# A four-layer kernel on one core: the input loaded ahead of attention's weights, zero products around the first convolution, table products between pairs of tiles, the kernels' low parts on VectorE

## The chip, the core and the metric

One core of a Trainium2 chip runs the kernel. The metric is the device time of one execution in microseconds (us), taken as the median of several runs. The kernel drives five queues by hand: TensorE (PE; its weight loads are listed as PEld), VectorE (DVE), ScalarE (ACT), GpSimd (POOL) and SyncE (SP), which issues most of the transfers. Every engine works through its own list in order, and waits on named semaphores.

## What is computed

The input x has 64 batches of 32 channels and 512 positions. Four layers add to it in turn, each the product of a conditioning step with a feed-forward step:

```python
x = x + ffn0(cond0(x))   # cond0: grouped convolution, 9 taps, plus a context bias; ffn0: W_org plus 8 experts (lora_down, lora_up),
                         #        mixed by a softmax over the mean of the tokens
x = x + ffn1(cond1(x))   # cond1: out = agg_w[b] @ x + agg_b[b], agg_w = softmax(mlp(embedding)) over 8 kernels; ffn1: top 16 of 64 experts
x = x + ffn2(cond2(x))   # cond2: as cond0; ffn2: W, b and a low-rank term with a mask over 8 experts
x = x + ffn3(cond3(x))   # cond3: as cond1; ffn3: W, bias and 16 low-rank updates
```

The small two-layer networks (gelu, gelu, softmax) that weigh the kernels of cond1 and cond3 depend on the embedding alone, and are computed once, at the start. So are the router tables: products of two weight matrices that the later layers use as one (lora_keys with Wq for layer 0, keys with Wq_w for layer 1, LiMEs with A for layer 2).

## The kernel before

x stays in on-chip memory as 16 tiles of 128 rows by 512 (a tile is four batches), in four groups of four tiles. A layer runs over the groups: a convolution or a mixing product per group, DVE's additions and 32x32 transposes that turn it, a split of the float32 result y into a rounded high part (ACT) and the remainder, the low part (DVE or GpSimd), and then products with a weight matrix split in the same way. `mm3` (L1187) makes the three products high x high, high x low and low x high, which the profile shows at L1189, L1190 and L1191. One such product is 128x128 times 128x512.

The change is in the prologue, the stretch up to the loop over the groups of layer 0. Its order before, engine by engine:

- **SP** (L267): the first convolution's weights (`stage`), four transfers of `xf` (the first group of x, with room for the borders), `raw_org` (the weights W_org, named worg), two transfers of `setup` and `setup32` (tables' factors), the kernels, the second convolution's weights, lora_dn, lora_up, then x itself, and the second group's `xf`.
- **ACT** (L370): issues the first part of `setup` (embedding, context weights and the attention network's weights, columns 0 to S_WQ0) and the constants `cst`. Then `gelu(0)`, worg's high parts (`raw_hi`, L400) with `gelu(1)` between them, the first half of y's high parts (`first_y_hi`, L390), attention's Exp, the copies out of the table products, the kernels' high parts (L454), the second half of y, and lora_dn's high parts.
- **POOL** (L621): four transfers of `fside`; the kernels' low parts (L649 to L654, by `lo`, L632), lora_up's low parts (`up_lo`), then the low parts of h (`h_lo`).
- **DVE** (L693): memsets, the convolution's weights, the context bias `ctx_b`; then the first half of y: four additions (`first_y`, L785), four transposes (`first_turn`, L793), worg's low parts (`org_lo`, L806) in turn with y's (`first_y_lo`, L800); attention's maxima; the second half of y; lora_dn's low parts, row sums, `softmax0` for the experts of layer 0 (L746 to L750), the attention weights (L850, L853), their low part (L857), and the experts' multiplication (`experts0`, L757).
- **PE** (L1183): ten products of zeros (L1282), 64 context products (L1292), `hidden(0)` (L1300), the first convolution (`conv`, L1200), `hidden(1)`, two zero products (`zeros(KEEP_UP)`, L1321), attention's four pairs of small products (L1344, L1345), `tables(0)` to `tables(2)` (L1307, L1310, L1313, into bank 7), then worg's products for tiles 0 and 1 in four phases r (`first_from_y`), then the same for tiles 2 and 3. After these come four parts of `h0_part` (products with lora_dn), with `scores0` after the first, the attention's transposes (L1380) and the experts' coefficients after the second, the bias products (L1391) and the kernels' mixing (`mix_kernels`, L1370) after the third. `up0_and_next` (products with lora_up, and the next group's convolution) follows.

PE's order is written out by hand; a wait in it holds up all that follows. The head of the worg stage:

```python
            for part in range(3):
                tables(part)

            for r in range(R):
                pe.wait_ge(s["org_lo"], r + 1)
                for t in range(2):
                    first_from_y(t, r)
```

Of the kernel before, what the change touches and what calls it, by code (L numbers as in the profile page):

```python
# [25 lines left out]
ALU = mybir.AluOpType  # L26
ACT = mybir.ActivationFunctionType
# [22 lines left out]
KEEP_UP = 2  # L50
# [18 lines left out]
def build(nc, t_in, out, scratch, scratch_agg, scratch_bias):  # L69
    ctx = ExitStack()  # L70
    with ctx:
# [135 lines left out]
        NAMES = """cst_in setup_in setup2_in kernels_in conv0_in conv2_in org_in dn_in up_in x_in stage_in w2s_in  # L207
# [60 lines left out]
        def _(sp):  # L268
# [102 lines left out]
        def _(act):  # L371
# [3 lines left out]
            act.dma_start(setup[:, 0:S_WQ0], t_in["setup"][:, 0:S_WQ0]).then_inc(s["setup_in"], 16)  # L375
            act.dma_start(cst[:, :], t_in["cst"]).then_inc(s["cst_in"], 16)
# [69 lines left out]
            copy(slices[:, :, ZS:ZS + E2], pb[7][:, R * E0:R * (E0 + E2)].rearrange("p (r e) -> p r e", r=R), ACT.Copy)\  # L446
                .then_inc(s["delta_slice_sb"], 1)
            act.wait_ge(s["kq1_zero"], 1)
            copy(KQ1[:, :, 0:E1], pb[7][:, 64:64 + R * E1].rearrange("p (r e) -> p r e", r=R), ACT.Copy).then_inc(s["kq1_hi"], 1)
# [5 lines left out]
            for r in range(R):  # L455
                first_y_hi(r, 1)
            act.wait_ge(s["dn_in"], 16)
            for c in range(4):
                raw_hi(1, raw_dn, c)
# [162 lines left out]
        def _(pool):  # L622
# [71 lines left out]
        def _(dve):  # L694
# [124 lines left out]

            first_y_half(0)  # L820
            org_lo(0)
            first_y_lo(0, 0)
# [9 lines left out]
            tt(KQ1[:, :, E1:2 * E1], pb[7][:, 64:64 + R * E1].rearrange("p (r e) -> p r e", r=R), KQ1[:, :, 0:E1].bitcast(F32),  # L832
               ALU.subtract).then_inc(s["kq1_lo"], 1)
# [8 lines left out]
            slices_f = setup[:, S_SLICE:S_ALL].rearrange("p (r e) -> p r e", r=R)  # L842
            tt(SL[:, :, Z2:2 * Z2], slices_f[:, :, 0:Z2], SL[:, :, 0:Z2].bitcast(F32), ALU.subtract).then_inc(s["slice_w_lo"], 1)
            tt(SL[:, :, 2 * Z2:2 * Z2 + 2 * E2], slices_f[:, :, ZS:SLICES], SL[:, :, ZS:SLICES].bitcast(F32),
               ALU.subtract).then_inc(s["slice_w_lo"], 1)
            softmax0(0)
            dve.wait_ge(s["att_zero"], 1)
            for j in range(2):
# [916 lines left out]
```

## Time and profile before

| | |
|---|---|
| median of 3 runs | 429.37 us (427.82 to 429.48) |
| the profiled execution, its own time | 431.75 us |
| its span, first to last instruction | 429.8 us |
| mean granted clock of TensorE, share of full | 0.987 |
| busy share PE, PEld, DVE, ACT, POOL | 97%, 74%, 62%, 29%, 18% |
| data moved | 33.18 MB, mean 77 GB/s |

The profile is of one execution; its durations are those of that execution, and its own time is its span with about 2 us around it. "Busy" for PE counts overlapping products as one stretch, so that 97% doesn't say how fast they ran; the granted clock says that (1.00 is 2.4 GHz, 0.50 is 1.2 GHz).

### The profile page before, as it was taken

Reading aid. Unit: us, or ns where it says so; the run is one execution under the profiler, and the core shown is the slowest. Engines: PE = TensorE matmul, PEld = TensorE weight load, DVE = VectorE, ACT = ScalarE, POOL = GpSimd, SP = SyncE. Lnnn points to the kernel's source line nnn. Section 1 sums busy time; section 2 is a strip of 40 time slices with the busy share of each in tenths; the row PEclk is TensorE's granted clock in tenths of the full one; section 3 lists DMA queues with packets and bytes.
Section 4 is the critical chain, followed back from the end, with each engine's and each line's share of the span. In section 5 each row is a group of like instructions: output and inputs, shape, how many; then the busy total and the mean of one; then the engine's idle time right before and its main releaser. Section 6 shows DMA issues by size and latency. Waiting matters only on the chain.

```text
span 429.8 us, 8831 instructions
## 1 busy us (share of the span) xinstructions
PE 418.6 (97%) x3540; PEld 318.7 (74%) x3540; DVE 266.8 (62%) x582; ACT 123.9 (29%) x298; POOL 75.7 (18%) x67
## 2 busy tenths in 40 slices
PE   6999899999999999999999999999999999999996
PEld 4787667868777888888888888776756567677785
DVE  4884465139127414768766767685869987777771
ACT  1552430122032014315232252220424333353250
POOL 2053520240051024010100101000000144044040
PEclk9779999999999999999999999999999999999999
DMA  8993235013001000002102015058330000021222
GB/s 272 317 381 80 45 81 146 2 38 110 0 0 49 0 2 26 2 1 75 51 26 89 10 50 170 3 172 286 100 99 2 2 0 4 0 75 51 99 75 98
DMA packets 31731, 33.18 MB, mean 77 GB/s; under 512 B 5814, under 2 KB 22582, under 8 KB 31160
## 3 DMA queue, kind: packets, MB, share of 16 engines
q1 hardware_dynamic: 31280, 32.11, 23.7%
q8 instruction: 26, 0.43, 0.4%
q10 hardware_dynamic: 288, 0.57, 0.4%
q14 instruction: 9, 0.07, 0.1%
q0 software_dynamic: 128, 0.00, 0.0%
HBM read 23.76 MB, written 8.91 MB: 76 GB/s over the span
## 4 chain that ended last, share of the span: by engine, by line
PE 87%; DVE 4%; DMA 3%; ACT 3%; SPq 1%; issue 1%; DVEq 0%; ACTq 0%
PE bank L1189 23%; PE bank L1191 22%; PE bank L1190 22%; PE bank L1200 6%; PE bank L1429 3%; DMA setup<-in_setup 2%; PE bank L1571 2%; PE bank L1449 2%; ACT F L534 1%; DVE y_lo L907 1%; PE bank L1516 1%; DMA xf<-scratch_x 1%; PE bank L1458 1%; PE bank L1459 1%; PE bank L1517 1%
## 5 line engine op out<-in xcount | busy, mean ns | idle before, releaser
L1189 PE MATMUL bank<-wa_hi,y_hi 128*128 128x512 f32 x192 | 78.5, 409 | 0.0
L1190 PE MATMUL bank<-wa_lo,y_hi 128*128 128x512 f32 x192 | 75.8, 395 | 0.0
L1191 PE MATMUL bank<-wa_hi,y_lo 128*128 128x512 f32 x192 | 75.6, 394 | 0.0
L1189 PEld LDWEIGHTS bank<-wa_hi,y_hi 128*128 128x128 f32 x192 | 36.5, 190 | 14.4 <-issue 4.6
L1191 PEld LDWEIGHTS bank<-wa_hi,y_lo 128*128 128x128 f32 x192 | 36.6, 191 | 8.0
L1190 PEld LDWEIGHTS bank<-wa_lo,y_hi 128*128 128x128 f32 x192 | 36.7, 191 | 7.3 <-issue 0.2
L741 DVE TENSOR_TENSOR x<-bank,x 128x512 f32<-128x512 f32 (+1 forms) x48 | 31.9, 676 | 9.1 <-PE bank L1191 9.0
L632 POOL TENSOR_TENSOR st_lo<-F,st_hi 128x512 fp32r<-128x512 f32 x16 | 20.6, 1289 | 85.4 <-ACT st_hi L415 83.7
L715 DVE TENSOR_TENSOR F<-bank,ctx_b 128x512 f32<-128x512 f32 x28 | 17.4, 683 | 26.4 <-PE bank L1200 26.4
L757 DVE TENSOR_TENSOR F<-bank,coef 128x512 f32<-128x512 f32 x16 | 10.9, 690 | 36.8 <-PE bank L1191 36.7
L534 ACT ACTIVATE F<-bank,bias_t 128x128 f32<-128x128 f32 x80 | 21.5, 393 | 32.2 <-PE bank L1429 30.1
L1200 PE MATMUL bank<-xf,conv 32*32 32x512 f32 x768 | 27.6, 604 | 2.3 <-DMA xf<-in_x 1.8
L384 ACT ACTIVATE y_hi<-y_all 128x512 fp32r<-128x512 f32 x28 | 15.4, 619 | 45.6 <-DVE y_all L722 45.6
L682 POOL TENSOR_TENSOR x<-x,bias 128x512 f32 (+1 forms) x16 | 20.1, 1291 | 40.1 <-PE bank L1429 40.1
L1189 PE MATMUL bank<-wa_hi,st_hi 128*128 128x512 f32 x64 | 25.5, 398 | 0.9 <-ACT agg_out L475 0.9
L1189 PE MATMUL bank<-y_hi,wa_hi 128*128 128x512 f32 x64 | 25.6, 401 | 0.2 <-ACT bias_t L480 0.2
L1189 PE MATMUL bank<-wb_hi,y_hi 128*128 128x512 f32 x64 | 25.6, 401 | 0.0
L1189 PE MATMUL bank<-wb_hi,st_hi 128*128 128x512 f32 x64 | 25.5, 398 | 0.0
L1191 PE MATMUL bank<-wb_hi,y_lo 128*128 128x512 f32 x64 | 25.1, 392 | 0.0
L1190 PE MATMUL bank<-y_lo,wa_hi 128*128 128x512 f32 x64 | 25.0, 391 | 0.0
L1191 PE MATMUL bank<-wb_hi,st_lo 128*128 128x512 f32 x64 | 25.0, 391 | 0.0
L1190 PE MATMUL bank<-wb_lo,y_hi 128*128 128x512 f32 x64 | 25.0, 390 | 0.0
(200 smaller groups left out, 748.6 us busy)
## 6 DMA issues: line engine op xcount, KB each, us to landing
xf<-in_x SPq DMA_DIRECT2D x16, 256.0 KB, 5.4
x<-in_x SPq DMA_DIRECT2D x4, 1024.0 KB, 17.8
scratch_x<-x SPq DMA_DIRECT2D x16, 256.0 KB, 2.1
xf<-scratch_x SPq DMA_DIRECT2D x16, 256.0 KB, 3.8
out_x<-x SPq DMA_DIRECT2D x16, 256.0 KB, 2.1
x<-in_worg SPq DMA_DIRECT2D x1, 1024.0 KB, 8.4
raw_dn<-in_lora_dn SPq DMA_DIRECT2D x1, 1024.0 KB, 12.3
raw_up<-in_lora_up SPq DMA_DIRECT2D x1, 1024.0 KB, 14.4
```

Of the source, the lines that this page charges most:

```text
L384: copy(y_hi[:, r, :], y_all[:, r, :], ACT.Copy).then_inc(s["y_hi"], 1)
L534: last = copy(F[:, b, t * P:(t + 1) * P], pb[b][:, t * P:(t + 1) * P], ACT.Identity, bias=bias_t[:, layer // 2, batch:batch + 1])
L632: return nc.gpsimd.tensor_tensor(dst, v, hi.bitcast(F32), ALU.subtract)
L682: nc.gpsimd.tensor_tensor(x_tile(i, t), x_tile(i, t), bias3[:, :], ALU.add).then_inc(s["bias3_added"], 1)
L715: tt(F[:, j].rearrange("p (n m) -> p n m", n=GB), pb[j][:, :].rearrange("p (n m) -> p n m", n=GB), ctx_b[:, layer // 2, j, bass.ds(i * GB, ...
L741: tt(xt, pb[4 + t][:, :], xt, ALU.add).then_inc(s["x_new"], 1)
L757: tt(F[:, c].rearrange("p (b o) -> p b o", b=GB), pb[(c + 2) % 4][:, :].rearrange("p (b o) -> p b o", b=GB), coef[:, c, :].unsqueeze(2).br ...
L1189: mm(out, lh, rh, start=first, stop=False, skip_group_check=True)
L1190: mm(out, lh, rl, start=False, stop=False, skip_group_check=True)
L1191: return mm(out, ll, rh, start=False, stop=last, skip_group_check=True)
L1200: last = mm(pb[j][32 * q:32 * q + 32, :].rearrange("p (t b m) -> p t b m", t=G, b=TB), w[rows, d, :], xf[rows, :, :, d + 32 * q:d + 32 * q ...
L1429: last = mm(pb[b][32 * q:32 * q + 32, t * P:(t + 1) * P].rearrange("p (r m) -> p r m", r=R), agg[rows, i * G + t, :], x[rows, i * G + t, : ...
```

## The change

Transfers: ACT issues only the columns up to S_MW of `setup` (embedding and context weights). The attention network's weights (S_MW to S_WQ0) and the constants `cst` are issued by SP, behind `xf` and ahead of worg. PE: six zero products stand where `hidden(0)` stood, ahead of the convolution; `hidden(0)` runs behind the convolution, and five zero products follow each of `hidden(0)` and `hidden(1)`. Attention's products are placed after the second phase of worg for tiles 0 and 1; `tables(0)` after the fourth, and `tables(1)` and `tables(2)` after tiles 2 and 3. The tables go to bank 0 in place of bank 7. ACT's and DVE's lists follow that order, DVE waits for attention after all four phases of the first half, and the attention weights are computed ahead of `softmax0`. The kernels' low parts go from GpSimd to DVE, one ahead of the tables' low parts and three behind `softmax0`.

```diff
-KEEP_UP = 2
+KEEP_UP = 5
...
@@ sync
             for t in range(G):
                 sp.dma_start(xf[:, t, :, 1:M + 1], xh_dram[t]).then_inc(s["xf_in"], 16)
+            sp.dma_start(setup[:, S_MW:S_WQ0], t_in["setup"][:, S_MW:S_WQ0]).then_inc(s["mw_in"], 16)
+            sp.dma_start(cst[:, :], t_in["cst"]).then_inc(s["cst_in"], 16)
             sp.dma_start(raw_org, t_in["worg"]).then_inc(s["org_in"], 16)
...
@@ scalar
-            act.dma_start(setup[:, 0:S_WQ0], t_in["setup"][:, 0:S_WQ0]).then_inc(s["setup_in"], 16)
-            act.dma_start(cst[:, :], t_in["cst"]).then_inc(s["cst_in"], 16)
+            act.dma_start(setup[:, 0:S_MW], t_in["setup"][:, 0:S_MW]).then_inc(s["setup_in"], 16)
...
             act.wait_ge(s["cst_in"], 16)
-            gelu(0)
             act.wait_ge(s["org_in"], 16)
             raw_hi(0, raw_org, 0)
-            raw_hi(0, raw_org, 1)
-            gelu(1)
-            raw_hi(0, raw_org, 2)
-            raw_hi(0, raw_org, 3)
+            gelu(0)
+            for c in range(1, 4):
+                raw_hi(0, raw_org, c)
             for r in range(R):
                 first_y_hi(r, 0)
+            gelu(1)
...
-            act.wait_ge(s["tables_ps"], 3)
-            copy(kq0[:, :, :], pb[7][:, 0:R * E0].rearrange("p (r e) -> p r e", r=R), ACT.Copy,
-                 scale=1.0 / (S * float(P) ** 0.5)).then_inc(s["kq0_sb"], 1)
-            slices = setup[:, S_SLICE:S_ALL].rearrange("p (r e) -> p r e", r=R)
...
-            act.wait_ge(s["kernels_in"], 48)
-            for j in range(2):
-                for h in range(2):
-                    copy(kern_r[:, j, h * D:(h + 1) * D], kernels[:, j, h * D:(h + 1) * D], ACT.Copy).then_inc(s["kern_hi"], 1)
             for r in range(R):
                 first_y_hi(r, 1)
             act.wait_ge(s["dn_in"], 16)
             for c in range(4):
                 raw_hi(1, raw_dn, c)
+            act.wait_ge(s["tables_ps"], 1)
+            copy(kq0[:, :, :], pb[0][:, 0:R * E0].rearrange("p (r e) -> p r e", r=R), ACT.Copy,
+                 scale=1.0 / (S * float(P) ** 0.5)).then_inc(s["kq0_sb"], 1)
+
+            act.wait_ge(s["kernels_in"], 48)
+            for j in range(2):
+                for h in range(2):
+                    copy(kern_r[:, j, h * D:(h + 1) * D], kernels[:, j, h * D:(h + 1) * D], ACT.Copy).then_inc(s["kern_hi"], 1)
+            act.wait_ge(s["tables_ps"], 3)
...
@@ gpsimd
-            for j in range(2):
-                for h in range(2):
-                    pool.wait_ge(s["kern_hi"], 2 * j + h + 1)
-                    part = slice(h * D, (h + 1) * D)
-                    lo(kern_r[64:KS, j, part], kernels[64:KS, j, part], kern_r[64:KS, j, part]).then_inc(s["kern_lo"], 1)
-            pool.wait_ge(s["kern_lo"], 4)
...
@@ vector
+            def kern_lo(j, h):
+
+                dve.wait_ge(s["kern_hi"], 2 * j + h + 1)
+                part = slice(h * D, (h + 1) * D)
+                tt(kern_r[64:KS, j, part], kernels[64:KS, j, part], kern_r[64:KS, j, part].bitcast(F32), ALU.subtract)\
+                    .then_inc(s["kern_lo"], 1)
+
             first_y_half(0)
-            org_lo(0)
-            first_y_lo(0, 0)
+            for r in range(R):
+                org_lo(r)
+                first_y_lo(r, 0)
             dve.wait_ge(s["att_ps"], 1)
...
-            for r in range(1, R):
-                org_lo(r)
-                first_y_lo(r, 0)
             first_y_half(1)
-            dve.wait_ge(s["kq1_hi"], 1)
...
             for r in range(R):
                 sum_rows(r)
-            dve.wait_ge(s["slice_w_hi"], 2)
-            dve.wait_ge(s["sl_zero"], 1)
...
-            softmax0(0)
             dve.wait_ge(s["att_zero"], 1)
...
+            kern_lo(0, 0)
+            dve.wait_ge(s["kq1_hi"], 1)
...
+            dve.wait_ge(s["slice_w_hi"], 2)
+            dve.wait_ge(s["sl_zero"], 1)
...
+            softmax0(0)
+            for j, h in ((0, 1), (1, 0), (1, 1)):
+                kern_lo(j, h)
             dve.wait_ge(s["attT_sb"], 1)
...
@@ tensor
-            hidden(0)
+            zeros(6)
             pe.wait_ge(s["conv_w"], CG)
             pe.wait_ge(s["border_set"], 1)
             pe.wait_ge(s["xf_in"], xf_bytes(0, 0))
             conv(0, 0)
+            pe.wait_ge(s["mw_in"], 16)
+            hidden(0)
+            zeros(KEEP_UP)
             pe.wait_ge(s["hid_sb"], 2)
             hidden(1)
             zeros(KEEP_UP)
...
             for r in range(R):
                 pe.wait_ge(s["org_lo"], r + 1)
                 for t in range(2):
                     first_from_y(t, r)
+                if r == 1:
+                    attention()
+            pe.wait_ge(s["setup2_in"], 32)
+            pe.wait_ge(s["y_f"], 1)
+            tables(0)
             pe.wait_ge(s["att_max"], 2)
             pe.wait_ge(s["att_exp"], 2)
-            pe.wait_ge(s["kq0_sb"], 1)
-            pe.wait_ge(s["delta_slice_sb"], 1)
-            pe.wait_ge(s["kq1_lo"], 1)
+            pe.wait_ge(s["ctx_ready"], 1)
             for r in range(R):
                 for t in range(2, G):
                     first_from_y(t, r)
+            pe.wait_ge(s["kq0_sb"], 1)
+            tables(1)
+            tables(2)
...
             h0_part(0)
+            pe.wait_ge(s["delta_slice_sb"], 1)
+            pe.wait_ge(s["kq1_lo"], 1)
             scores0(0)
```

`attention()` holds the wait for `hid_sb` and the four pairs of products that stood ahead of `tables(0)` before.

## Rows read from the trace of the kernel before

**Rows 1.** Page, part 4: shares of the chain that ended last.

```profile
PE 87%; DVE 4%; DMA 3%; ACT 3%; SPq 1%; issue 1%; DVEq 0%; ACTq 0%
```

**Rows 2.** Stretches: start:end, length, busy per engine, clock, DMA, GB/s.

```profile
7.00:8.00 1.00, 0.62 (x7) 0.48 (x4) 0.00 (x0) 0.28 (x2) 0.00 (x0) 1.00 1.30 289
15.00:16.00 1.00, 0.30 (x2) 0.30 (x2) 1.00 (x3) 0.49 (x3) 0.00 (x0) 0.80 0.98 229
16.00:17.00 1.00, 1.00 (x6) 1.00 (x6) 1.00 (x5) 0.98 (x4) 0.00 (x0) 0.50 0.94 343
25.00:26.00 1.00, 1.00 (x4) 0.76 (x4) 1.00 (x2) 1.00 (x4) 1.00 (x1) 0.58 1.05 387
```

**Rows 3.** Timeline of TensorE: start, length, what, idle before.

```profile
9.43 3.44 PE L1200 MATMUL bank<-xf,conv 32*32 32x512 f32 x96 [1.81 <-DMA xf<-in_x]
...
14.11 0.25 PE L1344 MATMUL bank<-cst,hid 128*64 128x8 f32 x2
...
14.71 0.28 PE L1345 MATMUL bank<-cst,ones 1*64 1x8 f32 x2
15.70 1.88 PE L1307 MATMUL bank<-cst,setup 128*128 128x8 f32 x8 [0.71 <-DMA setup<-in_setup]
...
21.11 0.80 PE L1189 MATMUL bank<-wa_hi,y_hi 128*128 128x512 f32 x1
...
41.37 0.30 PE L1380 MATMUL bank<-cst,att 64*72 64x64 f32 x2 [0.91 <-DVE att L853]
```

**Rows 4.** Chain of waits, 20 to 46 us: start, length, what.

```profile
22.76 0.43 PE bank L1189
...
28.16 0.23 PE bank L1191
...
37.22 0.30 PE bank L1225 x8
```

**Rows 5.** Timeline of TensorE's weight loads, 6 to 24 us.

```profile
6.96 0.52 PEld L1300 LDWEIGHTS bank<-setup 128*128 128x128 f32 x4
...
15.70 1.78 PEld L1307 LDWEIGHTS bank<-cst,setup 128*128 128x128 f32 x8 [0.81 <-DMA setup<-in_setup]
```

**Rows 6.** Transfers, whole run: issuer, KB each, us to landing.

```profile
setup<-in_setup ACTq DMA_DIRECT2D x1, 416.0 KB, 4.0
...
cst<-in_cst ACTq DMA_DIRECT2D x1, 140.0 KB, 5.5
```

**Rows 7.** Timeline of DVE, 12 to 17 us.

```profile
12.77 1.42 DVE L785 TENSOR_TENSOR F<-bank,ctx_b 128x256 f32<-128x256 f32 x4 [3.05 <-PE bank L1200]
...
15.44 0.65 DVE L806 TENSOR_TENSOR wa_lo<-x,wa_hi 128x512 fp32r<-128x512 f32 x1
16.01 0.41 DVE L800 TENSOR_TENSOR y_lo<-y_all,y_hi 128x256 fp32r<-128x256 f32 x1
```

**Rows 8.** Timeline of ACT, 11 to 17 us.

```profile
11.81 1.15 ACT L400 ACTIVATE wa_hi<-x 128x512 fp32r<-128x512 f32 x2 [3.57 <-DMA x<-in_worg]
13.49 0.52 ACT L396 ACTIVATE hid<-bank,cst 128x64 f32<-128x64 f32 x2 [0.53 <-PE bank L1300]
...
15.55 1.34 ACT L390 ACTIVATE y_hi<-y_all 128x256 fp32r<-128x256 f32 x4 [0.51 <-DVE y_all L793]
```

**Rows 9.** Timeline of DVE, 24 to 44 us.

```profile
24.17 4.26 DVE L800 TENSOR_TENSOR y_lo<-y_all,y_hi 128x256 fp32r<-128x256 f32 x4 [1.82 <-ACT y_hi L390]
...
38.30 0.47 DVE L750 TENSOR_SCALAR sc_p<-sc_e,sc_r 16x512 f32<-16x512 f32 x1
...
38.92 2.38 DVE L853 TENSOR_SCALAR att<-att_e,att_r 64x24 f32<-64x24 f32 x2
...
43.94 1.29 DVE L757 TENSOR_TENSOR F<-bank,coef 128x512 f32<-128x512 f32 x2
```

**Rows 10.** Timeline of POOL, 20 to 45 us.

```profile
22.44 5.37 POOL L632 TENSOR_TENSOR kern_r<-kernels,kern_r 8x512 fp32r<-8x512 f32 x4 [18.79 <-ACT kern_r L454]
38.75 5.01 POOL L632 TENSOR_TENSOR wa_lo<-raw_up,wa_hi 128x512 fp32r<-128x512 f32 x4 [10.94 <-ACT wa_hi L400]
```

More of the change, by code:

```diff
@@ L204, in build @@
         pb = [ctx.enter_context(nc.psum_tensor(f"bank{i}", [P, D], F32)) for i in range(8)]
-        NAMES = """cst_in setup_in setup2_in kernels_in conv0_in conv2_in org_in dn_in up_in x_in stage_in w2s_in
+        NAMES = """cst_in mw_in setup_in setup2_in kernels_in conv0_in conv2_in org_in dn_in up_in x_in stage_in w2s_in
             agg_stored agg_in out_done spill_done b3_in
@@ L459, in _ @@
                 raw_hi(1, raw_dn, c)
+            act.wait_ge(s["tables_ps"], 1)
[6 more added lines that the diff above has]
+            act.wait_ge(s["tables_ps"], 3)
+            slices = setup[:, S_SLICE:S_ALL].rearrange("p (r e) -> p r e", r=R)
+            copy(slices[:, :, ZS:ZS + E2], pb[0][:, R * E0:R * (E0 + E2)].rearrange("p (r e) -> p r e", r=R), ACT.Copy)\
+                .then_inc(s["delta_slice_sb"], 1)
+            act.wait_ge(s["kq1_zero"], 1)
+            copy(KQ1[:, :, 0:E1], pb[0][:, 64:64 + R * E1].rearrange("p (r e) -> p r e", r=R), ACT.Copy).then_inc(s["kq1_hi"], 1)
             act.wait_ge(s["delta_slice_sb"], 1)
@@ L839, in _ @@
                 sum_rows(r)
-            dve.wait_ge(s["slice_w_hi"], 2)
-            dve.wait_ge(s["sl_zero"], 1)
[L842 to L845, printed above, removed]
-            softmax0(0)
             dve.wait_ge(s["att_zero"], 1)
@@ L854, in _ @@
                    att_r[:, j:j + 1], None, ALU.mult).then_inc(s["att_ready"], 1)
+            kern_lo(0, 0)
+            dve.wait_ge(s["kq1_hi"], 1)
+            tt(KQ1[:, :, E1:2 * E1], pb[0][:, 64:64 + R * E1].rearrange("p (r e) -> p r e", r=R), KQ1[:, :, 0:E1].bitcast(F32),
+               ALU.subtract).then_inc(s["kq1_lo"], 1)
+            dve.wait_ge(s["slice_w_hi"], 2)
+            dve.wait_ge(s["sl_zero"], 1)
+            slices_f = setup[:, S_SLICE:S_ALL].rearrange("p (r e) -> p r e", r=R)
+            tt(SL[:, :, Z2:2 * Z2], slices_f[:, :, 0:Z2], SL[:, :, 0:Z2].bitcast(F32), ALU.subtract).then_inc(s["slice_w_lo"], 1)
+            tt(SL[:, :, 2 * Z2:2 * Z2 + 2 * E2], slices_f[:, :, ZS:SLICES], SL[:, :, ZS:SLICES].bitcast(F32),
+               ALU.subtract).then_inc(s["slice_w_lo"], 1)
+            softmax0(0)
+            for j, h in ((0, 1), (1, 0), (1, 1)):
+                kern_lo(j, h)
             dve.wait_ge(s["attT_sb"], 1)
@@ L1306, in tables @@
                     if part == 0:
-                        last = mm(pb[7][:, r * E0:(r + 1) * E0], setup[:, S_WQ0 + r * M:S_WQ0 + (r + 1) * M], cst[:, C_KEYS0:C_KEYS0 + E0],
+                        last = mm(pb[0][:, r * E0:(r + 1) * E0], setup[:, S_WQ0 + r * M:S_WQ0 + (r + 1) * M], cst[:, C_KEYS0:C_KEYS0 + E0],
                                   start=(r == 0), stop=True, skip_group_check=True)
                     elif part == 1:
-                        last = mm(pb[7][:, 32 + r * E2:32 + (r + 1) * E2], setup32[:, T_A2T + r * M:T_A2T + (r + 1) * M],
+                        last = mm(pb[0][:, 32 + r * E2:32 + (r + 1) * E2], setup32[:, T_A2T + r * M:T_A2T + (r + 1) * M],
                                   setup32[:, T_LIMEST:T_LIMEST + E2], start=False, stop=True, skip_group_check=True)
                     else:
-                        last = mm(pb[7][:, 64 + r * E1:64 + (r + 1) * E1], setup32[0:16, T_WQ1 + r * M:T_WQ1 + (r + 1) * M],
+                        last = mm(pb[0][:, 64 + r * E1:64 + (r + 1) * E1], setup32[0:16, T_WQ1 + r * M:T_WQ1 + (r + 1) * M],
                                   setup32[0:16, T_KEYS1:T_KEYS1 + E1], start=False, stop=True, skip_group_check=True)
@@ L1337, in first_from_y, with attention @@
                     worg[0][:, r, :], worg[1][:, r, :], r == 0, False)
-            pe.wait_ge(s["cst_in"], 16)
-            pe.wait_ge(s["hid_sb"], 4)
-            pe.wait_ge(s["ones_set"], 1)
-            for j in range(2):
-                att_ps = pb[6][0:B, 4 * B + j * K1:4 * B + (j + 1) * K1]
-                mm(att_ps, hid[:, j, 1, :], cst[:, C_MW2 + j * K1:C_MW2 + (j + 1) * K1], start=(j == 0), stop=False, skip_group_check=True)
-                last = mm(att_ps, ones[0:1, 0:B], cst[0:1, C_MB2 + j * K1:C_MB2 + (j + 1) * K1], start=False, stop=True, skip_group_check=True)
-            last.then_inc(s["att_ps"], 1)
-            pe.wait_ge(s["setup2_in"], 32)
-            pe.wait_ge(s["ctx_ready"], 1)
-            for part in range(3):
-                tables(part)
+            def attention():
+                pe.wait_ge(s["cst_in"], 16)
+                pe.wait_ge(s["hid_sb"], 4)
+                pe.wait_ge(s["ones_set"], 1)
+                for j in range(2):
+                    att_ps = pb[6][0:B, 4 * B + j * K1:4 * B + (j + 1) * K1]
+                    mm(att_ps, hid[:, j, 1, :], cst[:, C_MW2 + j * K1:C_MW2 + (j + 1) * K1], start=(j == 0), stop=False, skip_group_check=True)
+                    last = mm(att_ps, ones[0:1, 0:B], cst[0:1, C_MB2 + j * K1:C_MB2 + (j + 1) * K1], start=False, stop=True, skip_group_check=True)
+                last.then_inc(s["att_ps"], 1)
             for r in range(R):
```

6 lines of the change are left out of this document (removed).

## The prediction

> **What bounds the kernel now.** I read the page's chain first [rows 1]: TensorE holds 87% of the chain that ended last, so a microsecond counts where TensorE waits or runs slowly. The table of one-microsecond stretches [rows 2] shows where that is. The granted clock is 1.00 (2.4 GHz), falls in the stretch 15 to 16 (mean 0.80, so at about 15.6 us), stays at 0.50 (1.2 GHz), and is back at about 25.84 (mean 0.58 in 25 to 26). Ahead of the fall TensorE had idled from 7.62 to 9.43 [rows 3] and had then run the convolution, two zero products and small ones. The timeline of TensorE [rows 3] fills in the rest: the 24 table products run from 15.70 to 21.11, and only then does the first product with worg start. In the chain [rows 4] a product of 512 columns takes 0.43 us at the low clock and 0.23 at the high one. From 25.84 on the products follow each other closely up to the scores, which end at 37.52 [rows 4]. I call that time S; everything behind it hangs on S.
>
> **The ledger from 15.7 to S, before.** Tables 5.4 us (15.70 to 21.11). 48 products with worg at 0.23 would be 11.0; 4.73 us of them (21.11 to 25.84) run at half speed, which costs half of that, 2.4, so some 13.3. Then 12 products for h's first part (2.8) and the scores (0.3). Sum 21.8, as is 37.52 - 15.70.
>
> **The front of the prologue, after.** Six zero products follow the context products at 6.96, where the first hidden layer stands now. That layer's weight loads are 0.13 apart (0.52 for four), against 0.22 at clock 0.50 (1.78 for eight) [rows 5], so the clock is high there: 6 x 0.23 = 1.4, and the convolution can start at 8.4. Its input must have landed: before, TensorE waited for it until 9.43 [rows 3], behind 416 + 140 KB of ACT's queue [rows 6]. Of these 160 KB stay ahead of it, and the other 396 KB at 289 GB/s [rows 2] are 1.4 us: 8.0. So the zero products set 8.4. Then two chains run to the first product. DVE's began 3.34 behind the convolution's start; additions and transposes took 2.67 (12.77 to 15.44), worg's low part and y's 1.0 [rows 7]: 8.4 + 3.3 + 2.7 + 1.0 = 15.4. ACT's begins when worg lands, 11.8 [rows 8]: four conversions at 0.58, one pair of gelus 0.52, and 0.46 + 0.41 for y's high and low parts [rows 7, 8]: 15.5. SP issues two more transfers ahead of worg, but in all the same bytes go ahead of it as before, so I leave it at 11.8; the other end is the 396 KB on top, 1.4 later. I take **15.7 for the first product** (bounds 15.3 and 17.0), against 21.11. The two hidden layers (0.6 each) and their ten zero products (2.3) fit between the convolution's end at 11.8 and 15.7.
>
> **The ledger after.** Attention's eight small products come between (0.9, as 14.11 to 14.99 before) [rows 3]. The tables run at the high clock, at 0.13 each as the hidden layer's loads: 24 x 0.13 = 3.1 (other end 5.4, as before). 48 products 11.0, h's first part and scores 3.1. A new wait: DVE waits for attention ahead of the second half of y, with its eight operations behind that wait and ACT's y conversions behind its Exp. Attention ends at 15.7 + 12 x 0.23 + 0.9 = 19.4; two tiny reductions (at most sc_p's 0.47 [rows 9]), additions 1.42, transposes about as much, conversion and low part 0.9: 23.6. TensorE gets there at 19.4 + 12 x 0.23 + 1.0 (first tables) = 23.2: 0.4 of waiting. The second tables wait for kq0, behind four y conversions (1.34) and four of lora_dn (2.3) on ACT [rows 8]: 22.7 + 1.3 + 2.3 + 0.2 = 26.5; TensorE arrives at 29.1, so that is hidden. The setup transfer (15.70) is wanted at 22: hidden. Sum 0.9 + 3.1 + 11.0 + 3.1 + 0.4 = 18.5 against 21.8: **S is 3.3 us earlier.** Both begin dense work at 15.7, so the gain is the clock's: about 2.3 on the tables and 2.3 on the products, less attention and waiting.
>
> **Behind S.** Before, TensorE idled 0.9 us for attention's weights (0.91 ahead of 41.37 [rows 3]): two DVE operations of 64x24 took 2.38 there [rows 9] beside GpSimd's operations on lora_up [rows 10]. That work is now done ahead. But three of the kernels' low parts take its place on DVE, with attention's low part and the experts' multiplication behind them, while GpSimd runs the same four operations. What that costs shows in the second half of y: four of DVE's took 4.26 beside GpSimd's kernel parts, 0.41 each without [rows 7, 9, 10]; each waits for a GpSimd operation. Bounds for one of the kernels' low parts: 0.65 alone [rows 7], and 1.25 + 0.55 when both alternate. By the nearest row, 1.1 to 1.4, three of them and attention's part end with GpSimd's fourth, near S + 6.8; before, the experts started at 43.94 [rows 9], S + 6.4. So the 0.9 is not kept and some 0.4 is lost, since the kernels' mixing, the bias copy and h's last part wait for the experts. The first kernel part and the tables' low parts lie under h's products. GpSimd is freed of 5.37 us [rows 10] for which nobody waited.
>
> 3.3 - 0.4 is **2.9 us**. From there on the order is the same and the transfers are released by these events, so it carries to the end. The profiled execution took 431.75 us (span 429.8 and 1.95 around it), which would become 428.8. The median of the runs is 429.37, 2.4 below it; I take the same 2.9 from the median: 426.5. That difference warns that the low stretch may be shorter in other runs.
>
> The Trainium skill, page "SBUF — State Buffer", section "SBUF: two separate sides", says that VectorE and GpSimd share a port pair under an exclusive lock: whichever starts first holds it for its whole instruction. By it GpSimd's operations would wait too, and the gain would be rival 1's 1.6 in place of 2.9; the rows show DVE held back, but GpSimd's operations only 0.09 longer (1.34 against 1.25).
>
> **Rivals.**
> 1. DVE and GpSimd alternate, each waiting for the other, and GpSimd comes first. It is a near tie: sc_p ends at 38.77 [rows 9], lora_up's first starts at 38.75 [rows 10]. Four of 1.25 and three of 0.55 in between end at S + 7.9, the experts start at S + 8.1, 1.7 later than before instead of 0.4: 427.8. For it: the kernels' parts have 512 columns (0.65 alone) where y's had 256 (0.41), so GpSimd's small growth there need not hold here; against it: that growth. Chance 0.23.
> 2. The clock falls at 15.6 all the same and comes back as long behind the first product as before (4.73 us): 2.4 lost, 428.9. For it: TensorE still idles between 11.8 and 15.7. Against: sixteen zero products stand where two stood. Chance 0.17.
> 3. Slower: the clock falls there and stays low as long as before, 10.24 us (15.60 to 25.84). Half of that, 5.1, is lost in products that ran at the high clock in the forecast: 2.9 - 5.1 = -2.2, 431.6. The point from which it decides is 21.4: with the clock at 0.50 for longer than 5.8 us, more is lost than gained. Against it: before, half of the low stretch held tables, not full products. Chance 0.07.
> 4. DVE is not held back, and the 0.9 is kept too: 3.3 + 0.9 = 4.2, 425.2. For it, only that GpSimd's first may start later; against it, all rows beside a GpSimd operation. Chance 0.08.
> 5. The change does not do what it says: the clock is still low at 7, the six products take 2.6 and the convolution starts at 9.6, later than before. 1.2 is lost: 427.7. Against: the loads at 6.96 are at the high level. Chance 0.03.
>
> The forecast has 0.42, with its own bounds of 425.4 (tables and waits at their least, first product at 15.3) to 428.0 (worg's bytes late).
>
> **How the numbers follow.** A measurement of this kernel tells 0.5%, 2.15 us, from no change: below 427.2 is faster. That is most of the forecast (0.37), rival 4, and what of rivals 1, 2 and 5 comes out better than worked out (0.09): 0.54. Above 431.5 is half of rival 3 and a rest for what I don't see: 0.08. What remains, 0.38, lies within. The range takes the forecast, rivals 4, 1 and 5, and half of rival 2: 424.8 to 428.9.
>
> **What would show it.** Right: a granted clock of 1.00 from 8 to 40 us; the first product with worg near 15.7, and 0.23 apart; the 24 tables in some 3.1 us; the scores' end near 34.2; no low part of y's second half above 0.5 us; the kernels' low parts on DVE at 1.1 to 1.8 beside GpSimd. Wrong: a 0.50 in any stretch from 10 to 30, a first product later than 17, or experts later than S + 7.5.

## The result, and the profile after

The changed kernel takes **432.82 us** (median of 5, 432.49 to 434.06) against 429.37 (5 runs, 427.60 to 430.13) on the same chip: ratio **1.0093 [1.0069, 1.0117]**, slower by some 0.9%. A second comparison gave 432.69 (6 runs) and 1.0066 [1.0038, 1.0094]. 426.5 was forecast, and the time lies outside the range. The profiled execution took 432.82, span 431.0, mean granted clock 0.992.

The shares of the chain that ended last, from the page of the kernel after (as [rows 1]):

```profile
PE 88%; DVE 6%; ACT 3%; DMA 1%; issue 1%; SPq 0%; DVEq 0%; ACTq 0%
```

TensorE has one per cent more, and DVE six in place of four: a first hint, no more, that the new time has to do with DVE. One-microsecond stretches of the kernel after, columns as in [rows 2]:

```profile
7.00:8.00 1.00, 1.00 (x5) 0.81 (x6) 0.00 (x0) 0.00 (x0) 0.00 (x0) 1.00 1.07 349
15.00:16.00 1.00, 0.68 (x4) 0.34 (x3) 1.00 (x3) 1.00 (x5) 0.00 (x0) 1.00 0.96 148
...
25.00:26.00 1.00, 1.00 (x6) 0.82 (x5) 1.00 (x3) 1.00 (x4) 0.00 (x0) 1.00 1.06 391
41.00:42.00 1.00, 0.20 (x16) 0.04 (x4) 1.00 (x1) 0.00 (x0) 0.94 (x1) 1.00 0.00 0
42.00:43.00 1.00, 0.04 (x1) 0.07 (x1) 0.97 (x3) 0.10 (x1) 0.00 (x0) 0.97 0.00 0
43.00:44.00 1.00, 1.00 (x2) 0.29 (x2) 1.00 (x2) 1.00 (x3) 0.32 (x1) 0.50 0.07 16
49.00:50.00 1.00, 1.00 (x4) 0.50 (x3) 0.19 (x1) 0.00 (x0) 0.00 (x0) 0.62 0.00 0
```

The clock is 1.00 in the stretches where it was 0.80, 0.50 and 0.58. But it falls at the end of the stretch 42 to 43 (0.97, so at 42.94), where it had been 1.00 before, and is back at 49.76 (0.62): 6.83 us at 1.2 GHz. TensorE's timeline, the lines that answer to [rows 3] and [rows 4]:

```profile
6.88 1.67 PE L1325 MATMUL bank<-kq 128*128 128x512 f32 x6
8.48 3.45 PE L1204 MATMUL bank<-xf,conv 32*32 32x512 f32 x96
...
15.64 0.47 PE L1193 MATMUL bank<-wa_hi,y_hi 128*128 128x512 f32 x1 [0.32 <-ACT y_hi L391]
...
22.25 0.95 PE L1311 MATMUL bank<-cst,setup 128*128 128x8 f32 x8
23.45 0.47 PE L1193 MATMUL bank<-wa_hi,y_hi 128*128 128x512 f32 x1 [0.25 <-DVE y_lo L796]
...
29.11 1.05 PE L1314 MATMUL bank<-setup 32*128 32x8 f32 x8
30.02 1.08 PE L1317 MATMUL bank<-setup 16*128 16x64 f32 x8
...
33.98 0.36 PE L1229 MATMUL bank<-kq,ysum 128*16 128x8 f32 x8
...
40.78 0.43 PE L1404 MATMUL bank<-attT,setup 8*32 8x64 f32 x16
42.96 1.20 PE L1381 MATMUL bank<-kern_r,att_r 72*64 72x512 f32 x2 [1.75 <-DVE F L753]
...
51.22 0.50 PE L1193 MATMUL bank<-wa_hi,st_hi 128*128 128x512 f32 x1 [0.93 <-ACT agg_out L477]
```

The front came as forecast: convolution at 8.48 (8.4 in the sum), first product with worg at 15.64 (15.7), tables 3.1 us in two halves (0.95, and 1.05 + 1.08), the wait for the second half of y 0.25 (0.4), and S, the scores' end, at 34.34 (34.2). Behind S it did not. TensorE has its 16 bias products at 40.78 and then stands idle for 1.75 us, released by the experts' multiplication; then come the clock's fall and the kernels' mixing in 1.20. What holds the experts is in the chain of waits (start, length, what):

```profile
34.05 0.30 PE bank L1229 x8
...
35.13 0.47 DVE sc_p L746
...
35.64 2.87 DVE kern_r L820 x2
...
39.04 1.78 DVE kern_r L820
...
40.85 1.24 DVE att_r L861
...
42.12 0.70 DVE F L753
...
44.29 0.79 PE bank L1193
45.08 0.43 PE bank L1194
```

Four operations of DVE's stand one behind the other from 35.64 to 42.09, then the experts at 42.12, S + 7.78. A product of h's last part takes 0.43, not 0.23. DVE's and GpSimd's timelines give the sizes ([rows 9], [rows 10] before); first DVE:

```profile
22.88 1.43 DVE L796 TENSOR_TENSOR y_lo<-y_all,y_hi 128x256 fp32r<-128x256 f32 x4 [0.48 <-ACT y_hi L391]
...
35.64 5.18 DVE L820 TENSOR_TENSOR kern_r<-kernels,kern_r 8x512 fp32r<-8x512 f32 x3
```

and GpSimd:

```profile
35.59 6.35 POOL L634 TENSOR_TENSOR wa_lo<-raw_up,wa_hi 128x512 fp32r<-128x512 f32 x4 [31.93 <-ACT wa_hi L401]
```

The second half of y takes 1.43 without GpSimd beside it, against 4.26 [rows 9]. The three low parts of the kernels take 1.73 each (5.18 / 3), and GpSimd's four operations on lora_up 1.59 each (6.35 / 4) in place of 1.25 [rows 10]. GpSimd started 0.05 ahead of DVE. Where the next phase begins (51.22), the kernel is 0.7 later than before (50.52, in the execution profiled first), though S came 3.2 earlier.

### The profile page after: what moved, and what is told of

It reads as the page before. It is cut to its first block, busy times and chain, and to the rows that moved or that the text cites. A ratio compares the mean times of both kernels' runs of the same rounds, so it can differ in the third digit from the quotient of the medians.

```text
span 431.0 us, 8859 instructions
## 1 busy us (share of the span) xinstructions
PE 420.6 (98%) x3554; PEld 318.8 (74%) x3554; DVE 268.8 (62%) x586; ACT 124.0 (29%) x298; POOL 71.7 (17%) x63
## 4 chain that ended last, share of the span: by engine, by line
PE 88%; DVE 6%; ACT 3%; DMA 1%; issue 1%; SPq 0%; DVEq 0%; ACTq 0%
PE bank L1193 23%; PE bank L1195 21%; PE bank L1194 21%; PE bank L1204 6%; PE bank L1442 3%; PE bank L1584 2%; PE bank L1462 2%; ACT F L536 1%; DVE y_lo L911 1%; DMA xf<-scratch_x 1%; DVE kern_r L820 1%; PE bank L1529 1%; PE bank L1286 1%; PE bank L1471 1%; PE bank L1530 1%
## 5 line engine op out<-in xcount | busy, mean ns | idle before, releaser
L1194 PE MATMUL bank<-wa_lo,y_hi 128*128 128x512 f32 x192 | 74.9, 390 | 0.0
L1193 PE MATMUL bank<-y_hi,wa_hi 128*128 128x512 f32 x64 | 26.8, 418 | 0.1
L1194 PE MATMUL bank<-y_lo,wa_hi 128*128 128x512 f32 x64 | 26.0, 406 | 0.0
L1195 PE MATMUL bank<-y_hi,wa_lo 128*128 128x512 f32 x64 | 25.9, 404 | 0.0
```

Of the source, the lines that this page charges most:

```text
L1193: mm(out, lh, rh, start=first, stop=False, skip_group_check=True)
L1194: mm(out, lh, rl, start=False, stop=False, skip_group_check=True)
L1195: return mm(out, ll, rh, start=False, stop=last, skip_group_check=True)
```

## The experiments

A second profile of the kernel before served as a measure (430.11 us, clock 0.991), since the first had an execution 2.4 us above the median. Its stretches:

```profile
17.00:18.00 1.00, 1.00 (x8) 1.00 (x9) 1.00 (x3) 0.99 (x2) 0.00 (x0) 0.72 1.06 434
23.00:24.00 1.00, 1.00 (x4) 0.81 (x3) 1.00 (x2) 1.00 (x3) 1.00 (x2) 0.50 1.06 391
24.00:25.00 1.00, 1.00 (x5) 0.77 (x5) 1.00 (x2) 1.00 (x3) 1.00 (x1) 0.87 1.03 381
```

and in it TensorE's scores, the experts, and the first product of the next phase:

```profile
34.96 0.36 PE L1225 MATMUL bank<-kq,ysum 128*16 128x8 f32 x8
41.73 1.88 DVE L757 TENSOR_TENSOR F<-bank,coef 128x512 f32<-128x512 f32 x3
48.31 0.49 PE L1189 MATMUL bank<-wa_hi,st_hi 128*128 128x512 f32 x1 [0.93 <-ACT agg_out L475]
```

The low stretch is 6.83 us there (17.44 to 24.27), where the execution of [rows 2] had 10.24, and S is 35.32, not 37.52. The distance from S to the experts is the same (41.73, S + 6.41). What was expected of this profile, and of a second one of the kernel after:

> The kernel before, unchanged, profiled once more. The fourth experiment has its order up to the scores, and there the low stretch lasted 6.8 us and the scores ended at 34.85, not 37.5. If the length of the low stretch differs from one execution to the next (Theory C), this profile's scores end anywhere from 34.5 to 37.6, with a low stretch of 3.4 to 10.3 us, and its own time differs from 431.75 by half the difference of the stretches. If the first profile is typical: 10.2 us again, scores at 37.5.

> The changed kernel, unchanged, beside the others on this chip. Theory A: TensorE's gap ahead of the kernels' mixing is 1.5 to 2 us again, GpSimd's first lora_up part starts ahead of DVE's second kernel part again or within 0.1 us of it, and a low stretch of 3.4 to 7 us begins within 3 us of the gap; time 4 to 5.5 us over the first experiment's 427.8. If the gap alone does not bring the fall every time, single runs without it come out 2 to 3.4 us faster.

The second profile of the kernel after has the idle time of 1.75, the fall (42.82) and the return (49.64) once more. So the late fall belongs to the kernel, while the early one of the kernel before varies in length. The two profiles of the kernel before differ by 1.64 us in time (431.75 and 430.11), about half of the 3.41 by which their low stretches differ, as expected.

The timed runs say the same of the late fall: all eleven of the changed kernel have a mean clock of 0.992 or 0.996, none of 1.000, and none is 2 us faster than the others (432.32 to 434.06). Five of them have 0.996, so about half of the low time, yet take only 0.5 less on average than the six at 0.992 (432.6 against 433.1). No trace shows one of these five, so where their low stretch lies is not known.

The table sums up the runs on the path behind S. The next phase is up0's first product. S and the two columns behind it come from one profiled execution each. Times are medians, from different comparisons, in which the kernel before had 428.68 to 429.65; each ratio is to the kernel before in the same comparison.

| kernel | low parts behind S | S | experts | next phase | time | ratio to before |
|---|---|---|---|---|---|---|
| before, second profile | none | 35.32 | S + 6.41 | S + 12.99 | 429.4 | 1 |
| after | 3 | 34.34 | S + 7.78 | S + 16.88 | 432.82 | 1.0093 |
| e1 | none, on GpSimd | 34.59 | S + 5.19 | S + 11.77 | 427.82 | 0.9959 |
| e2 | none, all ahead on DVE | 35.09 | S + 5.19 | S + 11.78 | 428.22 | 0.9991 |
| g1 | 1 | 35.38 | S + 5.66 | S + 12.27 | 428.54 | 0.9988 |
| g2 | 2 | 35.02 | S + 6.11 | S + 12.68 | 428.87 | 0.9995 |
| g4 | 3, GpSimd held | 34.64 | S + 4.79 | S + 11.66 | 428.18 | 0.9986 |
| e3 | 3, TensorE kept busy | 34.63 | S + 7.79 | S + 14.35 | 430.63 | 1.0047 |
| e4 (before, this part alone) | 3 | 34.85 | S + 8.20 | S + 14.78 | 432.04 | 1.0073 |

Compare the distances from S, not S itself, for S hangs on how an execution begins: the 64 context products took 1.10 us in the changed kernel's first profile, 1.50 in e2's and 1.83 in g3's, and the first product with worg came at 15.64, 16.38 and 16.70. From that product to S it is 18.7 in the changed kernel and in all experiments built on it, but for g1 (20.0, with a low stretch in between).

### e1: the kernels' low parts back on GpSimd, the rest of the change kept

```diff
+            for j in range(2):
+                for h in range(2):
+                    pool.wait_ge(s["kern_hi"], 2 * j + h + 1)
+                    part = slice(h * D, (h + 1) * D)
+                    lo(kern_r[64:KS, j, part], kernels[64:KS, j, part], kern_r[64:KS, j, part]).then_inc(s["kern_lo"], 1)
+            pool.wait_ge(s["kern_lo"], 4)
             for c in range(4):
                 up_lo(c)
...
-            kern_lo(0, 0)
...
-            for j, h in ((0, 1), (1, 0), (1, 1)):
-                kern_lo(j, h)
```

> The changed kernel with the kernels' low parts back on GpSimd, everything else as changed. Theory A (three low parts on DVE take turns with GpSimd's lora_up parts, the experts start 1.4 us later, TensorE idles 1.75 us at 41.2 to 42.96, and the clock falls to 0.50 at 42.94 for 6.8 us): the scores still end near 34.3, the experts start near 40.7 (S + 6.4), TensorE's gap ahead of the kernels' mixing is under 0.6 us, the granted clock stays at 1.00 from 8 to 60, and the time is 432.8 - 3.4 (clock) - 1.4 (experts) = 428.0, at or under the kernel before. Theory B (the clock falls near 43 because the stretch from 36 to 43 holds few full products, whoever does the low parts): a stretch at 0.50 again between 38 and 52, and the time stays at 431 or above. Theory C (the front's gain shows only in the profiled execution, whose low stretch was longer than in the timed ones): no stretch at 0.50 between 8 and 60 and yet no time below 429.

Measured: 427.82 (10 runs, 427.19 to 428.74), 0.9959 [0.9938, 0.9980]: faster than both kernels, by 1.8 us (0.9 to 2.7) than before by the ratio. The clock is 1.00 over the whole profiled execution. DVE, attention's low part and the experts:

```profile
38.80 0.95 DVE L857 TENSOR_TENSOR att_r<-attT,att_r 8x128 fp32r<-8x128 f32 x1 [2.94 <-ACT att_r L472]
39.78 2.05 DVE L759 TENSOR_TENSOR F<-bank,coef 128x512 f32<-128x512 f32 x3
```

and on TensorE the mixing, now without idle time ahead of it, and the next phase:

```profile
41.38 0.68 PE L1377 MATMUL bank<-kern_r,att_r 72*64 72x512 f32 x2
...
46.36 0.49 PE L1189 MATMUL bank<-wa_hi,st_hi 128*128 128x512 f32 x1 [0.93 <-ACT agg_out L477]
```

So everything that the change lost hangs on the one part that was put back. The other parts gain: in the two profiles S is 0.7 earlier than in the second one of the kernel before, and the experts stand 1.2 nearer to S. They came at S + 5.19, not at S + 6.4 as expected, since attention's weights are done ahead of the scores: where they took 2.38 [rows 9], DVE now idles for 2.94.

### e2, g1, g2: none, one or two of the low parts behind the scores

```diff
-            kern_lo(0, 0)
+            for j in range(2):
+                for h in range(2):
+                    kern_lo(j, h)
...
-            for j, h in ((0, 1), (1, 0), (1, 1)):
-                kern_lo(j, h)
```

That is e2; g1 leaves one part, (1, 1), behind the scores, and g2 the two with j = 1.

> The changed kernel with all four low parts of the kernels on DVE, but together at the place of the first, ahead of the tables' low parts and of the scores, where DVE idled 1.3 and 2.0 us and GpSimd has nothing to do. Theory A: the four take 0.68 each (29.7 to 32.4), the scores' end stays near 34.3, attention's low part waits for at most one operation of GpSimd, the experts start by 40.3 (S + 6.0), no gap over 0.5 us ahead of the kernels' mixing, clock 1.00 to 60, time 427.5 to 428.0. Theory B: 0.50 again between 38 and 52 and 431 or above. If moving them to DVE at all is what costs (the scores late behind them), the scores end later than 35.

> The changed kernel with three of the kernels' low parts at the place of the first and one left behind the scores' softmax. Theory A (each low part left behind costs one turn with GpSimd, 0.86 us as the three that cost 2.6 between the changed kernel, experts at S + 7.8, and the second experiment, S + 5.2): experts at S + 5.2 to 6.1, no gap ahead of the kernels' mixing above 0.3, clock 1.00 throughout, time 427.8 to 428.5. If any low part on DVE there brings the fall: a stretch at 0.50 after 40 and 431 or above.

> The changed kernel with two of the kernels' low parts left behind the scores' softmax. Theory A: experts at S + 6.5 to 7.0, a gap of 0.3 to 0.9 ahead of the kernels' mixing; if the fall hangs on the length of the gap, the clock stays at 1.00 and the time is 428.5 to 429.5; if it falls here too, 431 to 432.

Measured: e2 428.22 (0.9991 [0.9971, 1.0010]), g1 428.54 (0.9988 [0.9969, 1.0007]) and g2 428.87 (0.9995 [0.9976, 1.0014]), 10 runs each; none can be told from the kernel before. e2 is 0.2 above its range, and its S is later than 35, which had been named as the sign that the low parts hold up the scores. They don't: e2's first product with worg came 0.74 later than the changed kernel's, and its S is as far behind that product. DVE in e2, the four parts at their early place and the experts:

```profile
30.44 2.49 DVE L820 TENSOR_TENSOR kern_r<-kernels,kern_r 8x512 fp32r<-8x512 f32 x4
...
40.28 2.04 DVE L753 TENSOR_TENSOR F<-bank,coef 128x512 f32<-128x512 f32 x3
```

0.62 each with GpSimd idle, and the experts at S + 5.19. The parts behind S, one in g1 and two in g2:

```profile
36.69 1.79 DVE L820 TENSOR_TENSOR kern_r<-kernels,kern_r 8x512 fp32r<-8x512 f32 x1
36.32 3.48 DVE L820 TENSOR_TENSOR kern_r<-kernels,kern_r 8x512 fp32r<-8x512 f32 x2
```

With one and two behind S a part takes 1.79 and 1.74, the experts come at S + 5.66 and S + 6.11, and TensorE waits 0.1 at most ahead of the mixing. The third part is the expensive one: 5.66, 6.11, 7.78, and in time 428.54, 428.87, 432.82. DVE waits 2.94 for attention's high part anyway (the line at 38.80 in e1); one part lies in that time, two overrun it a little, and the third runs past it whole and leaves TensorE without work. The profiled execution of g1 had a low stretch at an unforeseen place, 32.18 to 35.59, while TensorE ran h's products without a pause; why is not known. Eight of its ten runs had a clock of 0.999 or 1.000.

### g4: the three parts where the change put them, but GpSimd waits until they are done

```diff
+            pool.wait_ge(s["kern_lo"], 4)
             for c in range(4):
                 up_lo(c)
```

> The changed kernel with one wait more: GpSimd starts its four operations on lora_up only when all four low parts of the kernels are there, so that the same three parts stand at the same place on VectorE, behind the scores, but beside nothing of GpSimd's. Theory (the two engines hold each other up, and the size of the parts is not the matter): the three parts take 0.6 to 0.7 each in place of 1.73, so end about 3.2 behind the scores' end S; attention's low part, then beside GpSimd's first operation, takes up to 1.3; the experts start at S + 5.2 to S + 6, TensorE is idle for less than 0.5 us ahead of the kernels' mixing, the granted clock stays at 1.00 there, and the time is 427.5 to 428.7. GpSimd's four operations end some 2 us later than before, near 43, and nobody waits for them. Rival (three more operations of VectorE's behind the scores are too much even without GpSimd): the parts take over 1.2 each or the experts start later than S + 7, the idle time ahead of the mixing stays over 1 us, and the time is 430 to 433.

Measured: 428.18 (12 runs, 427.93 to 428.81), 0.9986 [0.9970, 1.0003], not to be told from the kernel before. DVE:

```profile
35.94 1.89 DVE L821 TENSOR_TENSOR kern_r<-kernels,kern_r 8x512 fp32r<-8x512 f32 x3
38.85 0.55 DVE L862 TENSOR_TENSOR att_r<-attT,att_r 8x128 fp32r<-8x128 f32 x1 [1.03 <-ACT att_r L472]
39.43 1.29 DVE L754 TENSOR_TENSOR F<-bank,coef 128x512 f32<-128x512 f32 x2
```

and GpSimd:

```profile
37.98 5.09 POOL L634 TENSOR_TENSOR wa_lo<-raw_up,wa_hi 128x512 fp32r<-128x512 f32 x4 [34.30 <-DVE kern_r L821]
```

The parts take 0.63 each, the experts start at S + 4.79, earlier than in any other kernel here, and GpSimd's four operations, 2.4 us later, take 1.27 each again. One wait takes 4.6 us off the changed kernel (432.82 to 428.18; by the ratios to the kernel before, 3.4 to 4.6). It is thus not the number of DVE's operations but their running beside GpSimd's: 1.73 is most of 0.63 + 1.25 = 1.88, the two laid end to end.

### e3: the same delay, but TensorE kept busy

Eight products of 512 columns with zero weights go into the bank that the bias products use, ahead of the wait for the kernels' low parts (the sum in the bank stays as it is). DVE clears `zero_w` early, which the cut below leaves out.

```diff
             last.then_inc(s["bias_ps"], 1)
+            pe.wait_ge(s["zero_w_set"], 1)
+            for _ in range(8):
+                mm(pb[4][:, :], zero_w[:, :], KQ1[:, :, :].rearrange("p r e -> p (r e)"), start=False, stop=False, skip_group_check=True)
             pe.wait_ge(s["kern_lo"], 4)
```

> The changed kernel with eight products of a zero matrix, 512 columns each, added to the running sum of bank 4 ahead of TensorE's wait for the kernels' low parts (nothing of the result changes; DVE clears the zero matrix early). The low parts and their turns with GpSimd stay. Theory A: the experts still start near 42.1, the kernels' mixing near 43.0, but the clock stays at 1.00, h's last part takes 2.8 us in place of 5.3, and the time is 432.8 - 2.5 to 3.4, 429.4 to 430.3. If the clock does not follow that gap (Theory B), 0.50 again after 43 and 432.5 or above.

Measured: 430.63 (10 runs, 430.36 to 432.59), 1.0047 [1.0026, 1.0067]. On DVE nothing has changed:

```profile
35.93 5.18 DVE L822 TENSOR_TENSOR kern_r<-kernels,kern_r 8x512 fp32r<-8x512 f32 x3
...
42.42 1.89 DVE L754 TENSOR_TENSOR F<-bank,coef 128x512 f32<-128x512 f32 x3
```

while TensorE runs on through the gap:

```profile
41.42 2.13 PE L1411 MATMUL bank<-kq,zero_w 128*128 128x512 f32 x8
43.39 0.82 PE L1383 MATMUL bank<-kern_r,att_r 72*64 72x512 f32 x2
...
48.98 0.51 PE L1195 MATMUL bank<-wa_hi,st_hi 128*128 128x512 f32 x1 [0.93 <-ACT agg_out L478]
```

The clock stays at 1.00, h's last products are 0.23 apart, and the next phase comes at 48.98, 2.24 earlier than in the changed kernel, or 2.53 earlier measured from S (S + 14.35 against S + 16.88). The medians differ by 2.2 (432.82 - 430.63). So the clock's share by itself is 2.2 to 2.5 us. Eight of the ten runs have a mean clock of 1.000; the two at 0.996 take 432.6, as long as the changed kernel. What is left to e1, 430.63 - 427.82 = 2.8, is the experts' delay (42.42 against 39.78, 2.6).

### e4: the kernels' low parts on DVE in the kernel before, and nothing else

```diff
-            for j in range(2):
-                for h in range(2):
-                    pool.wait_ge(s["kern_hi"], 2 * j + h + 1)
...
-            pool.wait_ge(s["kern_lo"], 4)
             for c in range(4):
...
                 sum_rows(r)
+            kern_lo(0, 0)
...
+            for j, h in ((0, 1), (1, 0), (1, 1)):
+                kern_lo(j, h)
             dve.wait_ge(s["attT_sb"], 1)
```

> The kernel before with this one part of the change: the kernels' low parts on DVE, one ahead of the tables' low parts and three ahead of attention's low part, nothing else. Theory A: the three take turns with lora_up's parts, the experts start at S + 9 or later in place of S + 6.4 (they also stand behind the two attention operations), TensorE has a gap over 2 us ahead of the kernels' mixing, and the time is 1.5 to 6 us above the kernel before, 431 to 435, the upper end with a second stretch at 0.50. The second half of y is free of GpSimd: its low parts take 0.4 to 0.5 each. If these low parts are not what costs: 429 to 430.

Measured: 432.04 (5 runs, 431.20 to 433.42), 1.0073 [1.0041, 1.0104]. This part alone loses 3.1 us. The experts came at S + 8.20 and the gap was 1.22, both less than expected. The profiled execution shows 1.8 of the loss behind S (S + 14.78 against S + 12.99); where the rest lies is not shown. TensorE ahead of the mixing in the profiled execution (431.20, the shortest of the five):

```profile
43.88 0.96 PE L1374 MATMUL bank<-kern_r,att_r 72*64 72x512 f32 x2 [1.22 <-DVE F L751]
```

It idled for 1.22 there and the clock did not fall behind it: a gap makes a fall possible, not certain.

### f1, f2: what the zero products of the front do

f1 gives the kernel before six zero products behind its first hidden layer and five instead of two behind the second. f2 takes the added zero products out of e1. f1:

```diff
-KEEP_UP = 2
+KEEP_UP = 5
...
             hidden(0)
+            zeros(6)
```

and f2:

```diff
-KEEP_UP = 5
+KEEP_UP = 2
...
-            zeros(6)
             pe.wait_ge(s["conv_w"], CG)
...
             hidden(0)
-            zeros(KEEP_UP)
```

> The kernel before with the zero products alone: six behind the first hidden layer ahead of the convolution, five in place of two behind the second; no other part of the change. If the zero products are what keeps the clock (Theory A): no stretch at 0.50 from 10 to 30, the 24 tables in 3.1 us instead of 5.4, the scores' end near 33.5 (earlier than the changed kernel's 34.3, since attention is not placed between products), and a time at or below 427.5. If placing the tables between the tiles is what keeps it (Theory D): a stretch at 0.50 between 14 and 28 as before, scores' end 35 to 37.5, time within 1 us of the kernel before.

> The changed kernel with the low parts back on GpSimd (as in the first experiment) and without the added zero products: none ahead of the convolution, none behind the first hidden layer, two behind the second. The tables stay between the tiles. Theory A: the clock falls between 13 and 18 and is back within 7 us, the scores' end is 1.5 to 3.5 later than 34.6, time 429 to 431. Theory D: clock 1.00 throughout, scores' end near 34.6, time within 0.7 us of the first experiment's 427.8.

f1: 429.61 (10 runs, 427.85 to 430.59), 0.9994 [0.9970, 1.0018], no change. The stretches of its profile:

```profile
16.00:17.00 1.00, 1.00 (x10) 0.98 (x10) 1.00 (x5) 0.98 (x5) 0.00 (x0) 0.96 0.89 305
17.00:18.00 1.00, 1.00 (x6) 1.00 (x6) 1.00 (x3) 1.00 (x1) 0.00 (x0) 0.50 1.00 410
23.00:24.00 1.00, 1.00 (x5) 0.76 (x4) 1.00 (x2) 1.00 (x4) 1.00 (x2) 0.62 1.04 385
```

With all the zero products the clock still falls, at 16.93, while TensorE works on the tables, small products back to back from 15.48 to 19.7. My idea that the zero products keep the clock up fell with this run. f2: 428.08 (10 runs, 426.76 to 430.71), 0.9966 [0.9936, 0.9995]; without them the profiled execution had 1.00 all along, though TensorE idled for 1.04, 0.61 and 1.32 us ahead of the first product with worg, and that product (15.47) and S (34.15) came no later than with them. Only four of ten runs came out under 0.999 (two at 0.996, two at 0.992), against two of ten in e1 (0.996). So the zero products are neither enough (f1) nor needed (f2), though they may make a fall rarer. What is left of the change in the front is its order: full products from 15.5 on, with the tables between them. That the order is the cause is what remains, not what a run shows by itself; the new order of the transfers belongs to it and was not tried alone.

### g3: the best version once more, a wait moved

In e1 the next phase still waits 0.93 for agg_out. g3 moves that wait behind up0's first part:

```diff
+                pe.wait_ge(s["agg_sb"], 4)
                 pe.wait_ge(s["h_f"], 4 * i + 4)
...
             mix_kernels(1, 1)
-            pe.wait_ge(s["agg_sb"], 4)
```

> The first experiment's kernel (low parts back on GpSimd) with TensorE's wait for the four copies of the mixed kernels moved behind the first part of the lora_up products, ahead of the next convolution, which is the first to write those banks. In the first experiment TensorE idled 0.93 us there (45.43 to 46.36). If nothing else is late there, these 0.93 us go: 426.9 against 427.8; if the first lora_up products then wait for h's low part or lora_up's instead, no change: 427.5 to 428.2.

Measured: 427.64 (10 runs, 426.89 to 429.54), 0.9968 [0.9945, 0.9990]. The wait is gone from the trace: the next convolution starts at S + 13.52 in place of S + 14.73 in e1. But the time is e1's within the spread of either, and the profiled executions have the same span (425.8), since g3's began later (S at 35.37 against 34.59). g3 and e1 are the best versions found.

## Why the prediction was wrong, step by step

- **The front of the prologue: right in its times, not in its reason.** Each time of that ledger on TensorE's path came within 0.3 us. But what it had for the clock was sixteen zero products in place of two, and f1 and f2 show that these are neither enough nor needed. That the clock held there was, by that reason, luck.
- **"Behind S": the step that failed.** It took 1.1 to 1.4 for a low part beside GpSimd, "by the nearest row", the second half of y (4.26 for four), and had the experts at S + 6.8. Measured were 1.73 and S + 7.78. The y parts were the wrong row: 256 columns at 0.41 alone, beside operations of GpSimd's that grew by only 0.09, and the last of the four ran when GpSimd was done (27.81 by [rows 10]). The kernels' parts have 512 columns and take 0.63 alone; with them GpSimd's operations grew too, to 1.59. Rival 1 had this mechanism, GpSimd first, in strict turn, and the experts at S + 8.1; g4 shows it, since a wait that separates the two engines brings 1.73 back to 0.63 and 1.59 to 1.27. The Trainium skill, page "SBUF — State Buffer", section "SBUF: two separate sides", says of a VectorE operation with two inputs in SBUF and a GpSimd operation that reads SBUF that whichever starts first "gets the pair for the whole instruction; the other fully blocks". The trace agrees, in both directions, 1.73 against 0.63 on VectorE and 1.59 against 1.27 on GpSimd, though not to the last tenth: a turn of the two is 0.15 shorter than their sum.
- **What the late experts do to TensorE: a term put at nothing, and the largest part of the miss.** Rival 1 priced the delay as 1.3 more behind S, at a constant clock. But TensorE has nothing left but the bias products from 40.78, idles for 1.75, and the clock falls for 6.83 us over h's last 12 products. e3 prices that at 2.2 to 2.5. I had looked for a fall only in the stretch from 10 to 30 us, where one had been; the new gap was never asked whether it brings its own.
- **The basis of the sum: mis-sized.** 3.3 us at S was right against the execution of [rows 2 to 4] (3.2 measured), but that one had the longest low stretch seen. Of 89 timed executions of the kernel before in the experiments' comparisons, 9 have a mean clock of 0.987 or 0.988 like it (431.2 us on average), 47 one of 0.990 to 0.992 (429.6), and 33 one of 0.994 to 0.996 (427.9). Against the second profile S is only 1.0 earlier. The prediction noted the warning (2.4 between profile and median) and took the whole gain from the median all the same.

With those three the sum closes: against the second profile, S 1.0 earlier, the experts' distance 1.4 longer (7.78 - 6.41), the clock 2.5 (from S, by e3); -1.0 + 1.4 + 2.5 = +2.9. The next phases of the two profiled executions differ by 51.22 - 48.31 = 2.9, their times by 432.82 - 430.11 = 2.7. The forecast was -2.9: of the 5.8 between, the clock is 2.5, the basis 2.3 and the price of the low parts 1.0. Of the rivals, 2, 3 and 5 placed their loss in the front, where nothing was lost, and 4 had DVE not held back; rival 3's kind of loss (full products at half clock) did happen, 27 us later than it said.

What stays open: why the clock fell behind the gap in the changed kernel and not behind 1.22 us in e4's profiled execution, what made the stray low stretch in g1's, where the shorter low stretch of five runs of the changed kernel lies, and which part of the new order keeps the clock up in the front.

## What to carry to other kernels

Work handed from GpSimd to VectorE was cheap here where GpSimd was not at its own operations (e2, g4), or where VectorE had time to spare (g1, g2): lay the two in order with a wait, or put VectorE's share where GpSimd is idle, and take the price from a row of the same width. Ask of every new wait of TensorE's what it does to the clock behind it: the products at half speed cost 2.2 to 2.5 us here, behind an idle time of 1.75. And before a gain is summed from one profile, see from the spread of the runs whether that execution is a usual one.

## What was not expected of the hardware

- One kernel had low stretches of different length from execution to execution: 10.24 us in the first profile of the kernel before, 6.83 in the second. The mean clocks of its runs fall into three groups, whose times are 431.2, 429.6 and 427.9 on average.
- The clock fell at 16.93 in f1 with TensorE at the tables from 15.48 on and busy 1.00 in every stretch. "Busy" in a profile does not say that the clock will hold.
- One low part of the kernels costs VectorE the same beside GpSimd whether one, two or three stand in a row (1.79, 1.74, 1.73).
